# First attention with a four-bank PSUM pool, eight probability slots, and normalisation before the transposes

## The edit

Every head's probabilities are multiplied by the reciprocal of their row sum on VectorE (`even`), before they are transposed. The spread reciprocals, their transposes and copy, and the product behind the values are gone; the high and low parts of the output are taken from PSUM. Probabilities have eight slots instead of four. Four psF banks serve the projections, all transposes and the values by a fixed table of uses. Three of 16 copies of transposed probabilities go to VectorE, 13 stay on ScalarE. While the weights load, six slots stand ready instead of four. The order of work on TensorE, VectorE and ScalarE is written out anew.

```diff
         NQ = 3 * C
...
-        qkT = sb("qkT", [P, 2, 2, L])
+        qkT = sb("qkT", [P, NG, 2, L])
         v32 = sb("v32", [P, 2, TB, C])
-        prob = sb("prob", [P, G, TB, L])
+        prob = sb("prob", [P, NP, TB, L])
         pT = sb("pT", [P, G, TB, L])
-        den = sb("den", [P, 2, TB, G])
-        rd = sb("rd", [P, TB, G])
-        rden = sb("rden", [P, TB, G * D0])
...
+        nmax = sb("nmax", [P, NP, TB])
+
+        psF = [pb(f"psF{i}", [P, C]) for i in range(4)]
         psS = [pb(f"psS{i}", [P, TB, L]) for i in range(G)]
-        psP = [pb(f"psP{i}", [P, TB, L]) for i in range(2)]
-        psO = pb("psO", [P, 2, L])
 
         consts_loaded, const_ready = sem("consts_loaded"), sem("const_ready")
...
 
-        def before(b, g):
-
-            return (b, g - 1) if g else (b - 1, NG - 1)
-
-        def after(b, g):
-
-            return (b, g + 1) if g < NG - 1 else (b + 1, 0)
+        F_USES = [[("p15", -1), ("o3", -1), ("p2", 0), ("t2", 0), ("p4", 0), ("p7", 0), ("p9", 0), ("out1", -1), ("p13", 0)],
+                  [("p1", 0), ("o0", 0), ("p8", 0), ("t0", 1), ("o2", 0)],
+                  [("q0", 1), ("q1", 1), ("p3", 0), ("p5", 0), ("p6", 0), ("v1", 1), ("hT0", 2), ("o1", 0), ("out0", -1), ("t1", 1)],
+                  [("p14", -1), ("k0", 1), ("p0", 0), ("k1", 1), ("v0", 1), ("t3", 0), ("hT1", 2), ("p10", 0), ("p11", 0), ("p12", 0)]]
+
+        def place(use):
+            return next((i, [n for n, _ in uses].index(use)) for i, uses in enumerate(F_USES) if use in [n for n, _ in uses])
+
+        def bank_of(use):
+            return psF[place(use)[0]]
+
+        TAKEN = {"q0": (q_taken, TB, 1), "q1": (q_taken, TB, 2), "k0": (k_taken[0], 1, 1), "k1": (k_taken[1], 1, 1),
+                 "v0": (v_taken, TB, 1), "v1": (v_taken, TB, 2), "hT0": (h32_ready, CC, 2), "hT1": (h32_ready, CC, 4),
+                 "out0": (y_bias, TB, 1), "out1": (y_bias, TB, 2)}
+        TAKEN |= {f"t{g}": (t_taken[g], 1, 1) for g in range(NG)}
+        TAKEN |= {f"o{g}": (oTl_ready, NG, g + 1) for g in range(NG)}
+        TAKEN |= {f"p{h}": (pT_ready[h % G], NG, h // G + 1) for h in range(H0)}
+
+        def wait_bank(eng, use, b):
+
+            bank, at = place(use)
+            uses = F_USES[bank]
+            step = b - uses[at][1] if uses[at][1] > 0 else b + (-uses[at][1])
+            for back in range(1, 4 * len(uses)):
+                name, shift = uses[(at - back) % len(uses)]
+                turn = shift + (at - back) // len(uses)
+                bb = step + turn if turn >= 0 else step - (-turn)
+                if bb.live():
+                    taken, per, k = TAKEN[name]
+                    wait(eng, taken, bb.count(per, k))
+                    return
 
         with nc.Block() as block:
...
                 def softmax(b, h):
                     wait(act, max_ready, b.count(H0, h + 1))
-                    if h % G == 0:
-                        wait(act, rden_ready, b.count(NG, h // G - 1))
+                    wait(act, even_ready[h % NP], (b if h >= NP else b - 1).count(2, (h // NP - 1) % 2 + 1))
                     for qc in range(TB):
-                        ins = act.activation(prob[:, h % G, qc, :], prob[:, h % G, qc, :], ACT.Exp, scale=-1.0,
-                                             bias=nmax[:, h % G, qc:qc + 1], accum_out=den[:, h // G % 2, qc, h % G:h % G + 1])
+                        ins = act.activation(prob[:, h % NP, qc, :], prob[:, h % NP, qc, :], ACT.Exp, scale=-1.0,
+                                             bias=nmax[:, h % NP, qc:qc + 1], accum_out=den[:, h % NP, qc:qc + 1])
                     ins.then_inc(exp_ready, 1)
 
                 def take_probs(b, h):
                     wait(act, p_ready, b.count(H0, h + 1))
-                    if h % G == 0:
-                        wait(act, pv_ready, b.count(NG, h // G))
-                    act.activation(pT[:, h % G, :, :], psP[h % 2][:, :, :], ACT.Copy).then_inc(pT_ready, 1)
-
-                def take_denominators(b, g):
-                    wait(act, rdp_ready, b.count(NG, g + 1))
-                    wait(act, o32_ready, b.count(NG, g))
-                    act.activation(rdT[:, :], psO[:, 1, :], ACT.Copy).then_inc(rdT_ready, 1)
+                    wait(act, pv_ready, b.count(NG, h // G))
+                    act.activation(pT[:, h % G, :, :].rearrange("p k l -> p (k l)"), bank_of(f"p{h}")[:, :], ACT.Copy)\
+                       .then_inc(pT_ready[h % G], 1)
 
                 def output_high(b, g):
-                    act.wait_ge(o32_ready, b.count(NG, g + 1))
-                    if g == 0:
-                        wait(act, proj_ready, (b - 2).count(TB, TB))
-                    act.activation(oTh[:, b.par, g, :], o32[:, :], ACT.Copy).then_inc(oTh_ready, 1)
+                    act.wait_ge(pv_ready, b.count(NG, g + 1))
+                    wait(act, proj_ready, (b - 2).count(TB, TB))
+                    act.activation(oTh[:, b.par, g, :], bank_of(f"o{g}")[:, 0:L], ACT.Copy).then_inc(oTh_ready, 1)
 
                 weights.load_and_round(act, 0, weights.all)
...
                 def transposes_p(b, h):
-                    wait(pe, exp_ready, b.count(H0, h + 1))
-                    wait(pe, pT_ready, b.count(H0, h - 1))
+                    use = f"p{h}"
+                    wait(pe, even_ready[h % NP], b.count(2, h // NP + 1))
+                    wait_bank(pe, use, b)
                     for kc in range(TB):
                         for qc in range(TB):
-                            last = pe.transpose(psP[h % 2][:, kc, qc * P:(qc + 1) * P], prob[:, h % G, qc, kc * P:(kc + 1) * P],
-                                                ident[:, :])
+                            last = pe.transpose(bank_of(use)[:, kc * L + qc * P:kc * L + (qc + 1) * P],
+                                                prob[:, h % NP, qc, kc * P:(kc + 1) * P], ident[:, :])
                     last.then_inc(p_ready, 1)
 
                 def values(b, g):
-                    if g == 0:
-                        wait(pe, v_taken, b.count(TB, TB))
-                    wait(pe, o32_ready, b.count(NG, g))
-                    wait(pe, pT_ready, b.count(H0, (g + 1) * G))
+                    wait(pe, v_taken, b.count(TB, TB))
+                    wait_bank(pe, f"o{g}", b)
+                    for j in range(G):
+                        wait(pe, pT_ready[j], b.count(NG, g + 1))
                     for kc in range(TB):
                         for j in range(G):
-                            last = pe.matmul(psO[j * D0:(j + 1) * D0, 0, :], v32[:, b.par, kc, (g * G + j) * D0:(g * G + j + 1) * D0],
+                            last = pe.matmul(bank_of(f"o{g}")[j * D0:(j + 1) * D0, 0:L], v32[:, b.par, kc, (g * G + j) * D0:(g * G + j + 1) * D0],
                                              pT[:, j, kc, :], start=(kc == 0), stop=(kc == TB - 1))
                     last.then_inc(pv_ready, 1)
-                    wait(pe, rden_ready, b.count(NG, g + 1))
-                    for qc in range(TB):
-                        last = pe.transpose(psO[:, 1, qc * P:(qc + 1) * P], rden[:, qc, :], ident[:, :])
-                    last.then_inc(rdp_ready, 1)
...
-                def denominators(b, g):
-                    dve.wait_ge(exp_ready, b.count(H0, (g + 1) * G))
-                    wait(dve, rdp_ready, b.count(NG, g))
-                    dve.reciprocal(rd[:, :, :], den[:, g % 2, :, :]).then_inc(rd_ready, 1)
-                    dve.wait_ge(rd_ready, b.count(NG, g + 1))
-                    dve.tensor_copy(rden[:, :, :].rearrange("p q (j d) -> p q j d", j=G),
-                                    rd[:, :, :].unsqueeze(3).to_broadcast([P, TB, G, D0])).then_inc(rden_ready, 1)
-
-                def group_output(b, g):
-                    dve.wait_ge(rdT_ready, b.count(NG, g + 1))
-                    wait(dve, oTl_ready, b.count(NG, g))
-                    dve.tensor_tensor(o32[:, :], psO[:, 0, :], rdT[:, :], ALU.mult).then_inc(o32_ready, 1)
+                def denominators(b, pair):
+                    h = 2 * pair
+                    dve.wait_ge(exp_ready, b.count(H0, h + 2))
+                    for i in range(2):
+                        wait(dve, even_ready[(h + i) % NP], (b if h >= NP else b - 1).count(2, (h // NP - 1) % 2 + 1))
+                    two = slice(h % NP, h % NP + 2)
+                    dve.reciprocal(rd[:, two, :], den[:, two, :]).then_inc(rd_ready, 2)
+
+                def even(b, h):
+                    dve.wait_ge(rd_ready, b.count(H0, h + 1))
+                    p = prob[:, h % NP, :, :]
+                    dve.tensor_tensor(p, p, rd[:, h % NP, :].unsqueeze(2).to_broadcast([P, TB, L]), ALU.mult)\
+                       .then_inc(even_ready[h % NP], 1)
+
+                def take_probs(b, h):
+                    dve.wait_ge(p_ready, b.count(H0, h + 1))
+                    wait(dve, pv_ready, b.count(NG, h // G))
```

(144 more changed lines are left out.)

395 lines of the change are left out of this document (202 added, 193 removed).

## The program it belongs to

```python
def attn(xin):                       # xin = layer_norm(x) * (scale1 + 1) + shift1
    qkv = (xin @ Wqkv.T + qkv_bias).reshape(Bs, Lx, 3, H, D)
    q, k, v = ...                    # [B, H, L, D]
    qn = q / max(norm(q), 1e-12) * sm
    kn = k / max(norm(k), 1e-12)
    scores = einsum('bhqd,bhkd->bhqk', qn, kn) + attn_bias
    p = softmax(scores, axis=-1)
    o = einsum('bhqk,bhkd->bhqd', p, v)
    return o @ Wproj.T + bproj
x = x + attn(...) * gamma1
# then: MLP of layer 0, attention and MLP of layer 1
```

## The kernel as it stood

| | |
|---|---|
| Time of the kernel before | 3384.09 us, median of 3 runs (3382.48 to 3384.4) |
| Profiled execution: its own time | 3385.68 us |
| Profiled execution: span | 3383.9 us, 48303 instructions |
| PE busy | 3079.0 us (91%) |
| PEld busy | 2394.9 us (71%) |
| DVE busy | 1374.1 us (41%) |
| ACT busy | 1384.5 us (41%) |
| POOL busy | 719.2 us (21%) |
| Granted TensorE clock, mean | 0.96 |

### One profiled run, no edit

How to read it: one execution, slowest core, us unless ns; L and a number is a source line. 1 busy time by engine, 2 the same in 40 slices (tenths; PEclk the granted TensorE clock), 3 DMA queues, 4 the chain that set the end, 5 groups by cost and what they waited for, 6 DMA issues and landing times. The chain is left out here.

```text
span 3383.9 us, 48303 instructions
## 1 busy us (share of the span) xinstructions
PE 3079.0 (91%) x16248; PEld 2394.9 (71%) x16248; DVE 1374.1 (41%) x3807; ACT 1384.5 (41%) x3422; POOL 719.2 (21%) x648
## 2 busy tenths in 40 slices
PE   4798899899749999999959999969999998999999
PEld 1566666666537777787747777748888886888887
DVE  3455555555442222222236666543333334333332
ACT  1576676667533223222326666632222223222221
POOL 0343443443301101111125555500000000000000
PEclk7899999999869999999979999979999998999999
DMA  5001101011140001111021111141111113112101
GB/s 200 16 23 45 39 28 44 32 35 38 33 146 28 27 33 44 43 43 44 32 81 41 58 58 58 45 138 44 38 38 65 44 41 112 38 38 69 43 25 38
DMA packets 97935, 176.72 MB, mean 52 GB/s; under 512 B 18368, under 2 KB 21312, under 8 KB 97360
## 3 DMA queue, kind: packets, MB, share of 16 engines
q1 hardware_dynamic: 90128, 147.15, 13.2%
q10 hardware_dynamic: 7632, 27.53, 2.3%
HBM read 131.39 MB, written 43.25 MB: 52 GB/s over the span
## 5 line engine op out<-in xcount | busy, mean ns | idle before, releaser
L530 ACT ACTIVATE a_prob<-a_prob,a_nmax 128x256 f32<-128x256 f32 x512 | 253.5, 497 | 151.2 <-DVE a_nmax L816 151.2
L2089 DVE TENSOR_TENSOR m_u<-m_psU,m_gate 128x512 f32<-128x512 f32 x128 | 88.5, 692 | 497.7 <-PE m_psU L104 497.2
L1061 ACT ACTIVATE m_act<-m_psU,m_b 128x512 f32<-128x512 f32 x128 | 87.9, 687 | 481.8 <-PE m_psU L104 481.8
L102 PE MATMUL a_psF<-a_wqkv,a_hh 128*128 128x512 f32 (+1 forms) x640 | 250.7, 392 | 9.6 <-DVE a_hl L1679 3.0
L1943 POOL TENSOR_TENSOR m_rstd<-m_var,m_minus_half 128x1 f32<-128x1 f32 x64 | 35.1, 549 | 1021.8 <-DVE m_var L2074 1021.8
L1166 DVE TENSOR_TENSOR m_ul<-m_act,m_uh 128x512 fp32r<-128x512 f32 x128 | 102.2, 803 | 367.4 <-ACT m_uh L1064 366.9
L1956 ACT ACTIVATE m_gate<-m_psG 128x512 f32<-128x512 f32 x128 | 76.5, 598 | 404.1 <-PE m_psG L104 403.7
L1961 ACT ACTIVATE m_uh<-m_u 128x512 fp32r<-128x512 f32 x128 | 81.0, 633 | 384.7 <-DVE m_u L2089 384.7
L103 PE MATMUL a_psF<-a_wqkv,a_hh 128*128 128x512 f32 (+1 forms) x640 | 235.7, 368 | 0.0
L104 PE MATMUL a_psF<-a_wqkv,a_hl 128*128 128x512 f32 (+1 forms) x640 | 234.9, 367 | 0.0
L451 POOL TENSOR_TENSOR a_norm<-a_norm,a_minus_half 128x32 f32<-128x32 f32 x32 | 180.8, 5650 | 226.7 <-DVE a_norm L803 226.6
(11 more groups left out here) (212 smaller groups left out, 7248.3 us busy)
## 6 DMA issues: line engine op xcount, KB each, us to landing
m_xin<-x SPq DMA_DIRECT2D x96, 256.0 KB, 2.8
a_xin<-x SPq DMA_DIRECT2D x32, 512.0 KB, 4.3
a_xres<-x SPq DMA_DIRECT2D x64, 256.0 KB, 4.0
x<-a_y SPq DMA_DIRECT2D x64, 256.0 KB, 2.0
m_xres<-x SPq DMA_DIRECT2D x64, 256.0 KB, 3.8
x<-m_y SPq DMA_DIRECT2D x64, 256.0 KB, 2.0
x3h<-m_y SPq DMA_DIRECT2D x32, 256.0 KB, 2.2
m_xres<-x3h SPq DMA_DIRECT2D x32, 256.0 KB, 3.5
```

What stands on the lines that cost most here:

```text
L102: eng.matmul(out, stat[0], mov[0], start=first, stop=False)
L530: ins = act.activation(prob[:, h % G, qc, :], prob[:, h % G, qc, :], ACT.Exp, scale=-1.0, bias=nmax[:, h % G, qc:qc + 1], accum_out=den[:, ...
L1061: act.activation(act32[:, j % 2, :], psU[j % 2][:, :], ACT.Gelu_apprx_tanh, bias=b1[:, j:j + 1]).then_inc(act_ready, 1)
L2089: dve.tensor_tensor(u32[:, j % 2, :], psU[:, :], gate[:, j % 2, :], ALU.mult).then_inc(u32_ready, 1)
```

## Timing with the edit

Faster: a run takes 2.4% less time than it did.

The changed kernel took 3300.61 us (median of 4 runs, 3299.44 to 3302.7) against 3383.28 us before (4 runs): ratio 0.9756, 95% interval 0.9739 to 0.9773. It is 82.7 us faster. The forecast was 3316 us, between 3270 and 3364.

The account below looks back on a forecast made before the run. TensorE was taken as the busiest engine, with VectorE nearly level after the change; about 46 us a batch, 4.3 us less, times 16 saves 69 us: 3384 - 69 = 3315 us. Prediction 3316 us, range 3270 to 3364.

Parts of the forecast that it names:

- TensorE waits for its one bank, and four banks end that: First attention: transposes of q and k wait 33.1 us in 600 for VectorE to empty the single psF bank; sharing removes this.
- The removed transposes as part of the gain: First attention, TensorE: dropping the transposes of the denominators saves 21.5 us in 600, 1.8 us a batch or a little less.
- TensorE's floor: First attention: TensorE's own time a batch after the change, put at about 42.5 to 43.5 us.
- VectorE's price: First attention: VectorE's busy time rises from 28 to about 41 us a batch; added copies and products take 15.4 us.
- 46 us a batch times 16: First attention: a batch takes about 46 us, 4.3 us less than before; over 16 batches this saves 69 us.
- a loss of 1.5 us a batch to the clock: First attention before the change: TensorE loses perhaps 1.5 us a batch at a granted clock of 0.96 to 0.97.
- the danger: First attention: VectorE waits for late exponentials and TensorE for VectorE; batch 52 us, about 3411 us; chance of slower 0.13.

## Looking back

### Why the prediction was right

Four kernels were compared that all normalise the probabilities before the transposes and have eight slots for them, and differ only in the division of the PSUM banks and in the orders of work of TensorE, VectorE and ScalarE. With the old orders all 16 copies of probabilities are ScalarE's, and the new steps stand in the places of the old ones; VectorE's reciprocals and products have to come in front of the transposes of the same group.

| | banks divided as before | four shared banks |
|---|---|---|
| orders as before | 3500.0 us | 3491.7 us |
| new orders | 3410.6 us | 3300.6 us |

The kernel before took 3383 to 3387 us. In the kernel with new orders and divided banks one copy of ScalarE stands a few steps earlier; by itself that move leaves 3299.1 us.

**The main cause.** The gain of 83 us is that of the shared banks and the new orders together, and with the new data flow neither brings it alone. Normalising first, with the old orders and divided banks, makes the kernel 113 us slower (3500.0 us against 3386.7). That number covers all of the change but the two factors, so also the eight slots, the doubled buffers for q, k and the statistics and GpSimd's order; it wasn't divided further. The new orders then win 89 us if the banks stay divided, and the shared banks another 110 us; with the old orders the shared banks win only 8 us. Not tried is the old data flow with four shared banks. So it isn't shown that the gain needs the normalisation in front of the transposes.

By the trace the first attention is 94 us shorter: TensorE is idle 34 us less and busy 61 us less. Of the busy time 28.8 us were the removed transposes. The rest goes with the granted clock: the stage has 75 us at the 1.2 GHz level before and 37.5 us after; how much of it that explains wasn't measured by itself. The waits tell the four kernels apart: TensorE's groups with more than 1.5 us of idle time sum to 98 us before the change, 65 us after it, 152 us with the new orders and divided banks, and 181 us with the old orders and shared banks. There the stage also holds 191 us at 1.2 GHz.

**TensorE waits for its one bank, and four banks end that: right.** The forecast counted 33.1 us in 600 before the transposes of q and k. After the change it is 7.5 us in 500. With the banks divided again under the new orders the kernel took 3410.6 us, 110 us more than with four shared banks. The Trainium skill, "Perfetto Trace Analysis", section Matmuls, says that independent groups of matmuls should rotate through different PSUM banks, so that emptying one overlaps with filling the next. The runs agree under the new orders (3410.6 against 3300.6 us), and those with the old orders (3500.0 against 3491.7 us) show that it isn't enough by itself.

**The removed transposes as part of the gain: wrong.** The forecast took 1.8 us a batch or a little less off TensorE's floor. With as many transposes put back the kernel took 3299.87 us, which is no difference. TensorE's waits shrank by 6.5 us in that trace, so they ran in part in time in which TensorE would have waited. What taking them out alone does to the old kernel was not tried.

**VectorE's price: right in kind, 3 us a batch too high.** About 41 us a batch were forecast. Measured are 102.3 of 120 us in a batch of 44.6 us, 38 us. With its 13 us of products left out the kernel took 3281.7 us, 19 us less: VectorE is dear in busy time and cheap in time.

**46 us a batch times 16: right in kind, the floor too high.** The batch came to 44.6 us, 5.7 us less than before and not 4.3 us. TensorE idles about 3.0 us of it (8.15 of 120 us), much as forecast, which left 2.5 to 3.5 us above the floor. It works 41.6 us, where the forecast put the floor at 42.5 to 43.5 us. This is the term that was mis-sized: the forecast named a loss of 1.5 us a batch to the clock and took little or none of it off, and the granted clock rose from 0.96 and 0.97 to 0.99 and 1.00. The count of 16 batches held by the trace: the stage ended 94.4 us earlier, of which 14.8 us came before its first output, 67 us in the next twelve batches (5.6 us each) and 12 us in the last ones. That 83 us were measured and not 94 is what the later stages, which the forecast left alone, gave back.

**The order of work had no term of its own.** The forecast named it only as the danger: each product between an exponential and its transposes leaves TensorE waiting for VectorE, and 3411 us. That mechanism is real. The old orders with the new data flow and four shared banks show it: TensorE waits 82 us in 480 us for normalised probabilities, and the kernel took 3491.7 us. Half of these waits lie at one place, 5.74 us once a batch, where VectorE makes the low part of the normed input h before it normalises the probabilities; whether moving that step alone would help wasn't tried. The new orders avoid the waits, but the forecast had worked out nothing that said they would: that its sum, which took the removal of the bank waits as given, came near has in this respect an element of luck. VectorE takes the maxima of heads 4 to 6 before it normalises heads 0 and 1, and those of the next batch's first heads before the turn ends, so that exponentials are ready when they are asked for; the eight slots hold what is begun. How much the eight slots alone bring was not tried: with four slots, head 4 would need the slot of head 0 before that is normalised, and the new orders would lock up.

**Left open.** The first output of the stage comes at 195.9 us where it came at 210.6 us. The six weight slots instead of four don't explain these 15 us: with the six slots and new orders but divided banks the first output comes at 213.8 us, with the six slots and old orders at 219.5 us (shared banks) and 219.9 us (divided). The first projection starts at 84.5 us before and at 80.2 to 82.0 us in all kernels with six slots. So this part of the gain, too, needs the shared banks and the new orders together; which step of the first batch it comes from wasn't looked for.

### What to carry to other kernels

Price an added step of a side engine by the wait that it ends and not by its busy time: here 13 us a batch of VectorE's work cost 1.2 us a batch under the new orders, while under the old orders and with divided banks the new data flow made the kernel 113 us slower. When a pool of buffers is widened, look at which wait comes next; with the old orders 57 us of waits for the bank went away, and 45 us of waiting for probabilities and 11 us for the output's low part took their place. Try such a change as a table of two by two, since the parts don't add up: 8 us for the shared banks alone, 89 us for the new orders alone, 199 us together. When an order of work is blamed, list its waits by place first: a single step may hold half of them.

### What the runs showed of the hardware

GpSimd and VectorE slow each other more after the change, though GpSimd's operations are the same. Duration in ns (least, median, most) of GpSimd's products by gamma, 200 to 800 us, before the change:

```profile
L467 POOL TENSOR_TENSOR a_y<-a_y,a_gamma x24: 1267/1276/1423, 211.4 to 776.3; 128x512 f32<-128x512 f32 x24
```

After it:

```profile
L492 POOL TENSOR_TENSOR a_y<-a_y,a_gamma x27: 1280/1722/1746, 199.9 to 784.8; 128x512 f32<-128x512 f32 x27
...
L894 DVE TENSOR_TENSOR a_prob<-a_prob,a_rd x217: 673/686/1768, 201.1 to 799.8; 128x512 f32<-128x512 f32 x109
```

With VectorE's normalising products left out:

```profile
L492 POOL TENSOR_TENSOR a_y<-a_y,a_gamma x27: 1258/1282/1740, 199.0 to 770.6; 128x512 f32<-128x512 f32 x27
```

The median goes from 1276 to 1722 ns and back to 1282 ns, and the products themselves take 686 ns at the median and up to 1768 ns. Sorted by what GpSimd does when they start, the 217 products fall into clear groups. The 99 with GpSimd idle throughout have a median of 684 ns. The 41 that start while GpSimd works on one of its 128x512 operations have a median of 1524 ns, and each ends 0.54 to 0.55 us after that operation ended. The 25 that had already started when such an operation began have 691 ns; there it is GpSimd's operation that is longer. The subtraction of 810 ns, from which the forecast took its price for a product, was a mean of the same two kinds: in the trace before, ten of them ran with GpSimd idle at a median of 692 ns, and twelve that started during a GpSimd operation at 927 ns. The products' own mean of 825 ns is near it for the same reason.

The Trainium skill, "SBUF — State Buffer", section "SBUF: two separate sides", says that a VectorE operation with two inputs in SBUF and a GpSimd operation that reads SBUF exclude each other for the whole instruction. The trace agrees for the 128x512 operations (1524 ns behind one, 684 ns without). It differs for GpSimd's power of 128x32 elements, which reads SBUF as well and takes 5.4 us in the profile: the 52 products that start while it runs have a median of 686 ns, as if it weren't there.
